# Scores and maxima of the first attention layer on strips of 32 array rows

**Trace summary.** The page is one execution under the profiler, slowest core; times in us unless marked ns, Lnnn a source line. Parts: engine busy times, 40 slices in busy tenths (PEclk is TensorE's granted clock), DMA queues, the critical chain, the costliest instruction groups (busy, mean ns, idle before and its releaser), DMA issues. The chain is left out here.

```text
span 2901.5 us, 50430 instructions
## 1 busy us (share of the span) xinstructions
PE 2575.3 (89%) x16540; PEld 1275.2 (44%) x16658; DVE 2289.4 (79%) x5728; ACT 1583.7 (55%) x3345; POOL 677.8 (23%) x861
## 2 busy tenths in 40 slices
PE   3648999999999999977685699999999999998799
PEld 2422454444444444421453234444454454442387
DVE  4868888888888887857576798888888888885476
ACT  1424666676666666666333246556666666665311
POOL 3247110101010101067212450010101011005653
PEclk8869999999999999988898699999999999998899
DMA  7574354434343334223796733030335253424764
GB/s 253 198 232 149 125 171 152 150 103 143 105 123 99 116 99 127 71 84 102 222 300 196 202 118 77 19 77 27 79 98 136 82 152 92 116 68 140 204 188 130
DMA packets 408908, 386.30 MB, mean 133 GB/s; under 512 B 108753, under 2 KB 362354, under 8 KB 407634
## 3 DMA queue, kind: packets, MB, share of 16 engines
q1 hardware_dynamic: 395490, 347.62, 40.0%
q0 software_dynamic: 13168, 35.55, 4.2%
HBM read 245.93 MB, written 137.12 MB: 132 GB/s over the span
## 5 line engine op out<-in xcount | busy, mean ns | idle before, releaser
L1365 ACT ACTIVATE layer_probs<-layer_score 128x512 f32<-128x512 f32 (+3 forms) x2560 | 1260.6, 534 | 810.6 <-PE layer_score L1591 660.8
L1444 DVE TENSOR_REDUCE layer_peaks<-layer_max 128x1 f32<-128x512 f32 x1536 | 974.6, 682 | 121.2 <-PE layer_max L1624 109.7
L1591 PE MATMUL layer_score<-layer_QT,layer_KZ 98*128 98x512 bf16 (+7 forms) x2489 | 801.0, 354 | 59.2 <-ACT layer_probs L1365 43.6
L1624 PE MATMUL layer_max<-layer_KZ,layer_QT 128*128 128x512 bf16 (+5 forms) x2513 | 756.1, 353 | 62.0 <-DMA layer_KZ<-kp 21.8
L1608 PE MATMUL layer_sums<-layer_probs,layer_V 128*32 128x512 f32 (+3 forms) x5120 | 581.3, 550 | 27.3 <-POOL layer_probs L1319 26.0
L1447 DVE CUSTOM_DVE_ANT_0 layer_max<-layer_max,layer_reach 128x128 f32<-128x128 f32 (+3 forms) x1024 | 482.6, 511 | 107.9 <-PE layer_max L1624 100.5
L1591 PEld LDWEIGHTS layer_score<-layer_QT,layer_KZ 128*128 128x128 bf16 (+1 forms) x2560 | 229.6, 98 | 530.2 <-ACT layer_probs L1365 357.0
L1319 POOL TENSOR_SCALAR_AFFINE_SELECT layer_probs<-layer_probs 128x512 f32<-128x512 f32 x256 | 164.1, 642 | 1154.1 <-ACT layer_probs L1365 1153.9
L1624 PEld LDWEIGHTS layer_max<-layer_KZ,layer_QT 128*128 128x128 bf16 (+1 forms) x2560 | 242.3, 98 | 411.8 <-DVE layer_peaks L1444 102.1
L1608 PEld LDWEIGHTS layer_sums<-layer_probs,layer_V 128*32 128x32 f32 x5120 | 120.3, 110 | 265.5 <-issue 197.2
L1324 POOL TENSOR_TENSOR layer_hrstd<-layer_hve,layer_half 128x1 f32<-128x1 f32 x67 | 36.3, 541 | 537.1 <-DVE layer_hve L1497 537.0
(11 more groups left out here) (285 smaller groups left out, 2787.9 us busy)
## 6 DMA issues: line engine op xcount, KB each, us to landing
layer_w<-in_L_ffn_w SPq DMA_DIRECT2D x134, 512.0 KB, 4.3
xs<-zeros SPq DMA_DIRECT2D x36, 256.0 KB, 3.8
layer_QT<-qp SPq DMA_DIRECT2D x48, 192.0 KB, 5.3
layer_KZ<-kp SPq DMA_DIRECT2D x48, 192.0 KB, 5.5
layer_eg<-in_L_ffn_experts_gate SPq DMA_DIRECT2D x72, 128.0 KB, 2.2
layer_eu<-in_L_ffn_experts_up SPq DMA_DIRECT2D x72, 128.0 KB, 2.3
layer_ed<-in_L_ffn_experts_down SPq DMA_DIRECT2D x72, 128.0 KB, 2.2
layer_slot_x<-xs SPq DMA_DIRECT2D x18, 512.0 KB, 4.7
```

What stands on the lines that cost most here:

```text
L1365: nc.scalar.activation(probs[:, m // 4 % QUADS, j, q0:TOK], score_b[m % SCORE_BANKS][:, q0:TOK], ACT.Exp)\
L1444: nc.vector.tensor_reduce(peaks[:, 4 * t + j, ch:ch + 1], max_b[k % MAX_BANKS][:], AX_X, ALU.max)\
L1591: nc.tensor.matmul(dst[:, q0:TOK], keys, queries, start=True, stop=True).then_inc(score_full, 1)
L1624: nc.tensor.matmul(dst[:, 0:w], queries, keys, start=True, stop=True).then_inc(peak_full, 1)
```

**Old kernel.**

| what | us |
|---|---|
| median of 3 runs | 2903.59 (2903.57 to 2905.73) |
| the profiled execution's own time | 2903.23 |
| span of the profile | 2901.5 |
| PE / DVE / ACT / POOL busy | 2575.3 / 2289.4 / 1583.7 / 677.8 |
| mean granted TensorE clock | 0.947 |

**Reference program.**

```python
q3 = (x @ wq).reshape(b, t, h, 3).transpose(0, 2, 1, 3)
k3 = (x @ wk).reshape(b, t, h, 3).transpose(0, 2, 1, 3)
v = (x @ wv).reshape(b, t, h, hd).transpose(0, 2, 1, 3)
q_on_dir = jnp.einsum('bhtd,hd->bht', q3, head_dirs)
k_on_dir = jnp.einsum('bhtd,hd->bht', k3, head_dirs)
dot_scores = jnp.einsum('bhtd,bhsd->bhts', q3, k3) * scale
scores = dot_scores + q_on_dir[..., :, None] * k_on_dir[..., None, :]
scores = jnp.where(causal, scores, -jnp.inf)
attn = jax.nn.softmax(scores, axis=-1)
out = jnp.einsum('bhts,bhsd->bhtd', attn, v)
...
x = x + _L0_attn_ref(xn, ...) + _L0_ffn_ref(xn, ...)   # the feed-forward: 4 experts, the best 2 of each token
xn = _layernorm(x, axis=-1)
x = x + _L1_attn_ref(xn, ...) + _L1_ffn_ref(xn, ...)
```

**Modification.** Layer 0 keeps the keys of four heads stacked like the queries (`KZ` is 128 x 1 x T in place of 128 x 4 x T), loads them with one transfer a part in place of four, and no longer clears them. Each product of scores and of maxima reads only the 32 rows of its head. The model that orders the instructions knows three modes of the array: the full array, strips of columns, and strips of rows; in the last, products on different strips may overlap and are issued 0.02 us apart, and a change of mode costs 0.1 us after the last strip has ended.

```diff
--- before.py
+++ after.py
@@ -541,6 +541,8 @@
 SLOT_RING = 4
 WEIGHT_RING = 3
 TIE = 0.05
+ISSUE = 0.02
+FULL, COLUMNS = -1, -2
 LEAD = 0.06
 
 FIRST = {"turn_out": -1, "turn_q": -1, "peaks": 0, "scores": 1, "value": 2}
@@ -563,7 +565,7 @@
                     after = [("score", m - SCORE_BANKS)] if m >= SCORE_BANKS else []
                     if kt == 0 and j == 0:
                         after.append(("turn_q taken", u, g, turns - 1))
-                    put("pe", "scores", ("scores", (u, g, kt, j, m)), w / 2400, after, ("scores", m))
+                    put("pe", "scores", ("scores", (u, g, kt, j, m)), w / 2400, after, ("scores", m), tile=j if turns == 1 else FULL)
                     room = [("value", q - QUADS)] if q >= QUADS else []
                     put("act", "score", ("score", (u, g, kt, j, m)), w / 1200 + 0.175, [("scores", m)] + room, ("score", m))
                     m += 1
@@ -575,7 +577,7 @@
                     after.append(("values", u))
                 if kt == 0 and q:
                     after.append(("sums", u - (g == 0), (g - 1) % S.GB))
-                put("pe", "value", ("value", (u, g, kt, q)), 4 * w / 2400 + 0.05, after, ("value", q), narrow=True)
+                put("pe", "value", ("value", (u, g, kt, q)), 4 * w / 2400 + 0.05, after, ("value", q), tile=COLUMNS)
                 q += 1
             put("dve", "sums", ("sums_out", (u, g)), 0.69, [("value", q - 1)], ("sums", u, g))
             put("pe", "turn_out", ("turn_out", (u, g)), 0.45, [("sums", u, g)], ("turn_out", u, g), frees=("y", u, g))
@@ -601,7 +603,7 @@
                         after = [("peak", k - MAX_BANKS)] if k >= MAX_BANKS else []
                         if u and g < 2 and t == c == j == 0:
                             after.append(("pair", u, g))
-                        put("pe", "peaks", ("peaks", (u, g, t, j, c, k)), w / 2400, after, ("peaks", k))
+                        put("pe", "peaks", ("peaks", (u, g, t, j, c, k)), w / 2400, after, ("peaks", k), tile=j if turns == 1 else FULL)
                         put("dve", "peak", ("peak", (u, g, t, j, c, k)), w / 960 + 0.155 + 0.05 * (c == g), [("peaks", k)], ("peak", k))
                         k += 1
             if turns == 1:
@@ -749,9 +751,9 @@
                                                            for engine in ("pe", "act", "dve", "pool", "sp"))
         self.count_banks()
 
-    def put(self, engine, lane, step, took, after, name, frees=None, lands=0, narrow=False):
+    def put(self, engine, lane, step, took, after, name, frees=None, lands=0, tile=FULL):
         self.lanes[engine].setdefault(lane, []).append(
-            {"step": step, "took": took, "after": after, "name": name, "frees": frees, "lands": lands, "narrow": narrow})
+            {"step": step, "took": took, "after": after, "name": name, "frees": frees, "lands": lands, "tile": tile})
 
     def arrange(self):
         lanes, clock, done = self.lanes, dict.fromkeys(self.lanes, 0.0), {}
@@ -760,7 +762,7 @@
         total, given = dict.fromkeys(party.values(), 0.0), dict.fromkeys(party.values(), 0.0)
         for lane, entries in lanes["pe"].items():
             total[party[lane]] += sum(entry["took"] for entry in entries)
-        fills, narrow = [], False
+        fills, mode, strips = [], FULL, [0.0] * 4
 
         def share(name):
             return given[name] / total[name]
@@ -773,8 +775,13 @@
                     return None
                 when, by = done[name]
                 at = max(at, when + (LATENCY if by != engine else 0))
-            turn = TURN if engine == "pe" and entry["narrow"] != narrow else 0
-            return max(at, clock[engine] + turn), at
+            free = clock[engine]
+            if engine == "pe":
+                if min(entry["tile"], 0) != mode:
+                    free = max(strips) + TURN
+                elif mode == 0:
+                    free = max(free, strips[entry["tile"]])
+            return max(at, free), at
 
         def pick(engine):
             heads = [(*found, lane) for lane, n in following[engine].items() if n < len(lanes[engine][lane])
@@ -798,14 +805,18 @@
             at, _, lane, engine = min(found)
             entry = lanes[engine][lane][following[engine][lane]]
             following[engine][lane] += 1
-            clock[engine] = at + entry["took"]
+            ends = clock[engine] = at + entry["took"]
             if engine == "pe":
-                narrow = entry["narrow"]
+                mode = min(entry["tile"], 0)
+                if mode == 0:
+                    strips[entry["tile"]], clock[engine] = ends, at + ISSUE
+                else:
+                    strips = [ends] * 4
                 given[party[lane]] += entry["took"]
                 if entry["frees"]:
                     fills.append(entry["frees"])
             if entry["name"]:
-                done[entry["name"]] = clock[engine] + (PE_TAIL if engine == "pe" else entry["lands"]), engine
+                done[entry["name"]] = ends + (PE_TAIL if engine == "pe" else entry["lands"]), engine
             self.order[engine].append(entry)
         assert all(n == len(lanes[engine][lane]) for engine in lanes for lane, n in following[engine].items())
 
@@ -950,7 +961,7 @@
     with ExitStack() as ctx:
         pool = Pools(nc, ctx, f"layer{layer}")
         sb, psum, sem = pool.sb, pool.psum, pool.sem
-        KZ = [sb(f"KZ{n}", [P, 4, T], BF16) for n in range(2)]
+        KZ = [sb(f"KZ{n}", [P, qw, T], BF16) for n in range(2)]
         QT = [sb(f"QT{n}", [P, qw, T], BF16) for n in range(2)]
         if stack:
             QA = sb("QA", [P, S.TB, qw * P], BF16)
@@ -1046,7 +1057,7 @@
             slot_in = [sem(f"slot_in{n}") for n in range(2)]
             weights_in = [sem(f"weights_in{n}") for n in range(2)]
             ff_in, mix_stored = ([sem(f"{name}{n}") for n in range(PAIR_RING)] for name in ("ff_in", "mix_stored"))
-        PAIR_LOADS = 5 if stack else 12
+        PAIR_LOADS = 2 if stack else 12
         causal = [(u, g, kt) for u in range(UNITS) for g in range(S.GB) for kt in range(GT * g, GT * (g + 1))]
         causal_rank = {block: n + 1 for n, block in enumerate(causal)}
 
@@ -1078,12 +1089,7 @@
                 arrived = (rest_in if part else pair_in)[u % 2]
                 if stack:
                     sp.dma_start(QT[u % 2][:, 0, cols], d["qT0"][hg, :, rows]).then_inc(arrived, 16)
-                    if u < 2 and part == 0:
-                        sp.wait_ge(ones_set if u else setup, u + 1)
-                        apart(sp, tick)
-                    for j in range(4):
-                        slot = slice(SLOT * j, SLOT * (j + 1))
-                        sp.dma_start(KZ[u % 2][slot, j, cols], d["kT0"][hg, slot, rows]).then_inc(arrived, 16)
+                    sp.dma_start(KZ[u % 2][:, 0, cols], d["kT0"][hg, :, rows]).then_inc(arrived, 16)
                 else:
                     heads = slice(hg % 2 * 4 * HD, (hg % 2 + 1) * 4 * HD)
                     for n, (q_part, k_part) in enumerate(PRODUCTS):
@@ -1288,7 +1294,6 @@
                 apart(pool_e, tick)
                 pool_e.wait_ge(gate_var, 1)
                 nc.gpsimd.tensor_tensor(row[1][:], row[0][:], half[:], ALU.pow).then_inc(gate_rstd, 1)
-                nc.gpsimd.memset(KZ[1][:], 0.0).then_inc(ones_set, 1)
             else:
                 nc.gpsimd.memset(KZ[0][M_ROWS, :, :], 1.0).then_inc(setup, 1)
                 pool_e.wait_ge(setup, 1)
@@ -1414,9 +1419,7 @@
             dve.wait_ge(keep["cleared"], layer + 1)
             apart(dve, tick)
             links = Chain(dve, chain)
-            if stack:
-                nc.vector.memset(KZ[0][:], 0.0).then_inc(setup, 1)
-            else:
+            if not stack:
                 links.link(nc.vector.memset(QM[:], 0.0))
             for kind, args in plan.dve:
                 if kind == "choose":
@@ -1586,8 +1589,9 @@
                     dst = score_b[m % SCORE_BANKS]
                     if m == 4 * NQ * u and u < 2 and not stack:
                         pe.wait_ge(setup, u + 1)
-                    keys = KZ[u % 2][SHIFTED, j, kt * P:(kt + 1) * P]
-                    queries = QT[u % 2][SHIFTED, 0 if stack else j, g * TOK + q0:(g + 1) * TOK]
+                    strip, h = (slice(SLOT * j, SLOT * (j + 1)), 0) if stack else (SHIFTED, j)
+                    keys = KZ[u % 2][strip, h, kt * P:(kt + 1) * P]
+                    queries = QT[u % 2][strip, h, g * TOK + q0:(g + 1) * TOK]
                     nc.tensor.matmul(dst[:, q0:TOK], keys, queries, start=True, stop=True).then_inc(score_full, 1)
                 elif kind == "value":
                     u, g, kt, q = args
@@ -1619,8 +1623,9 @@
                         pe.wait_ge(peak_taken, k - MAX_BANKS + 1)
                     dst = max_b[k % MAX_BANKS]
                     qt = (g * GT + t) * P
-                    queries = QT[u % 2][ROWS, 0 if stack else j, qt:qt + P]
-                    keys = KZ[u % 2][ROWS, j, ch * TOK:ch * TOK + w]
```

(3 more changed lines are left out.)

**After the run.** About level: a run takes 0.36% more time than it did.

The changed kernel takes 2915.11 us (median of 6 runs, 2906.84 to 2924.41), the kernel before 2904.66 us beside it. The ratio is 1.0036, 95% interval 1.0021 to 1.0051: a small loss, clear of the noise, where a gain of 78 us was forecast. The profiled execution of the changed kernel has a span of 2905.1 us and a mean granted clock of 0.915 (0.947 before).

What follows compares the result with a forecast made beforehand. PE was taken as the limit of layer 0's dense part, then DVE once PE was relieved. Saving 76 us there plus 8 us at the layer's ends, less 6 us for clock, gave net 78 us: 2825 us, range 2775 to 2880.

Steps and rivals of the forecast that it cites:

- PE is relieved by 100 us or more: Layer 0 scores and maxima: after overlap won and added mode changes paid, PE is freed of at least 100 us.
- DVE becomes the limit, at 94%: Layer 0, 400 to 1200 us: DVE's 680.4 us of work at 94% busy need 724 us, saving 76 us.
- thin beginning of the layer: Less dense start of layer 0: with its end, without key-buffer clearing and narrow loads, gives perhaps 8 us.
- PE is the limit in the dense part: Layer 0, 400 to 1200 us: PE, busy 784.5 of 800 us, is nearest limit; freed slots become DVE work.
- Half of the ideal 348 us: Layer 0 scores and maxima, holding PE about 464 us: strips overlap only partly, winning half of 348 us.
- Added changes of mode: Layer 0 on PE: added changes between strips and the full array cost some 60 to 80 us.
- the sum: Layer 0, 400 to 1200 us: the reckoning that DVE's work at 94% busy saves 76 us.
- 6 us for a lower clock: Deduction from the forecast gain: a lower granted clock costs 6 us.
- The strongest way to slower: PE loses its clock through gaps and quarter-height products, mode changes bind: about 2935 us; chance of slower 0.08.

**Why the prediction was wrong.**

The main cause: the strips' overlap was real, but almost all of it was paid back by what strips cost, changes of mode between 32-row strips and the full array and a lower clock; the rest went to the new order of the instructions. In the new order, products over all 128 rows took 2938.3 us (1.0123 times the kernel before); strips that could not overlap, because every head read the first head's rows, took 3128.7 us (1.0785, two executions 46 us apart); strips that could overlap took 2915.1 us (1.0036). So strips cost about 192 us and their overlap is worth about 217 us (the first two figures are known to some 30 us, their difference, 25 us, is measured directly). The 25 us do not cover the roughly 36 us by which the new order is slower when nothing overlaps. With strips in the old order the kernel took 2977.4 us (1.0249): the strips need the new order, and together they come out 0.36% behind.

The step of the prediction that failed is the one from "PE is relieved by 100 us or more" to "DVE becomes the limit, at 94%": in the dense part of the layer, 400 to 1200 us, PE was relieved by about 60 us there and DVE went from 85.1% to 87.3% only, 18 us of work where 76 us of time were forecast. A second one is the thin beginning of the layer, put at a gain: DVE lost 32 us of work there.

Point by point:

1. "PE is the limit in the dense part, and a freed slot becomes DVE work until DVE is full." This was right. With nearly every score and maximum of the kernel before cut to 128 columns, the kernel took 2799.3 us (0.9637) and DVE was busy 94% of 400 to 1000 us.

2. "Half of the ideal 348 us is won by overlap." This was about right. Between 400 and 1200 us the array spent about 201 us on scores and maxima that one by one would take about 349 us: 148 us saved in the stretch that holds three quarters of these products. Over the whole layer it is less: the other 632 products stream 115 us at full clock and held the array for about 119 us, because more than half of them ran at the lower level of the clock.

3. "Added changes of mode take 60 to 80 us." This term was too small. In the same 800 us there are 994 changes against 276, at up to 98 ns, which adds 70 us, and 174 second products behind a change start 104 ns late, another 18 us. Counted over the whole layer (1,243 changes against 426, 190 late products against none) this is about 100 us. The fine weaving of expert, value and attention products had cost nothing before between experts and attention: an expert product and the next score stood 216 ns apart, their pure streaming time. With strips every such seam is a change.

4. "PE is still relieved by 100 us, and DVE gets to 94%." This step failed, and it is the largest of the errors. The relief was 60 us in 800 (148 less 88), and about 45 us over the whole layer (464 less 319 us of array time, less the 100 us); the sum needed 76 us of time from the dense part. Of the 60 us, about 23 became more products (77 more scores and maxima and 26 more groups of four value products than the kernel before has weight loads for), and 24 to 40 became idle array: about 66 of 800 us against 26 to 42. What the idle array waits for is shown in part. From 400 to 1000 us, in the kernel before and in the changed one:

```profile
PEld layer_score L1591 <- ACT layer_probs L1365: 58.6, 144, 1.0
...
PEld layer_score L1595 <- ACT layer_probs L1370: 156.4, 265, 1.2
```

The scores now wait 156.4 us instead of 58.6 for ACT to free one of their two banks; most of this lies under other products that still stream, since the array is idle about 49 us there. A share of 94% was reached only with far more slack, where the array was idle about 142 of 600 us. I took the full share for a partial relief. That more banks would have turned the relief into DVE work is not shown.

5. "6 us for a lower clock; the thin beginning and end give 8 us." This had the wrong sign. Between 200 and 400 us, DVE did 143.1 instead of 174.8 us of work. In the first 100 us of it the granted clock was 0.50 instead of 0.88 (the 1.2 GHz level all the time), and 16 us went. With full rows in the first and last unit the clock there was 0.87 and 14 of the 16 us came back. In the next 100 us the clock at 1.00 brought little back (72.1 us, where strips throughout had 71.2 and the kernel before 86.6): that part is the new order's, which with full rows throughout showed 74.0 us at a clock of 1.00. The kernel with full rows at both ends took 2907.8 us (1.0020 [1.0004, 1.0036]), so the clock alone does not explain the outcome; but that kernel has no overlap in those two units either.

6. The strongest way to slower, put at 2935 us and a chance of 0.08, named a lost clock and binding mode changes. Both were seen, but the clock fell only at the beginning and the end of the layer (0.99 to 1.00 in the dense part), and the overlap paid for most of it, so the loss was 10 us and not 31.

That the strips and not the order lose the clock in this kernel's thin beginning is shown: 0.50 between 200 and 300 us with strips in either order, 0.88 and 0.90 with full rows in either order. The Trainium skill, "TensorEngine Tiling (Array Packing)", section "PSUM Bottleneck", says that after a fourfold faster TensorE the emptying of PSUM may become the limit; the run with short streams agrees (DVE at 94%), the changed kernel never got that far.

What stays open: how the 192 us of strip costs divide. By count, the strips without overlap have 1,243 changes of mode in the layer against 620 with full rows, and 184 late second products against 8, about 79 us at the distances above. The rest is put down to the clock, which was at its lower level for 416 us of the layer against 120 us. This division is an estimate. No run had strips at the full clock throughout. Why the new order is thin from 300 to 400 us was not tried, nor was an order with fewer changes of mode.

**What to carry to other kernels.**

Before small products are put on strips, count the seams, not only the products: each passage from strips to the full array and back costs about 0.1 us each way here, half of a 512-column product. Two such products that overlap save about 0.21 us and pay two seams for it, so nothing is won; three save 0.43 us. Here scores and maxima stood four together on average between two changes (1,928 in 484 runs), and yet the array worked only 1.7 times as fast on them, because only 770 of the 1,444 that followed another one started within 15 ns of it. It is the number that start together that counts. Longer runs on strips, or neighbours that are on strips too, are the obvious next thing; no run here tried them.

What a relief of one engine is worth is to be read from how idle that engine becomes afterwards. Run the kernel once with the streams cut short to see the ceiling (here 105 us) before the real change is built. And compare the order of the instructions by itself, with the products unchanged: here it cost 36 us that no term of the forecast held.

**What the runs showed of the hardware.**

A change between row strips and the full array, or between row and column strips, added 88 to 99 ns to the distance of two products of 512 bf16 columns (302 to 307 or 312 to 317 ns instead of 216, in 312 of 326 cases; most at 304, 305, 314 or 315); full products of two kinds behind each other added nothing.

The weight load of a full product was not pulled ahead over a change: it started 2 ns ahead of its product, against 214 ns ahead behind another full product. The first two full products of 256 f32 columns behind a change then stood 320 ns apart instead of 216 (533 instead of 429 with 512 columns), 174 cases in all.

In the kernels with strips the granted clock stayed at 0.50 between 200 and 300 us even when PE was busy 95.1 of 100 us and nothing overlapped, while products of the same widths over 128 rows, three quarters of whose keys are zeros, had 0.88 to 0.90 with PE busy 84 us. With the same 128 rows and short streams, PE busy 70.2 us, it was 0.67. In the dense part, with expert and value products between them, the strips of the changed kernel had 0.99 to 1.00.
